# Preparing the next phase's first groups in the last turns of the phase before it (four graph-attention phases, one core)

### What is the reference?

```python
h = jnp.maximum(_layernorm(x, axis=-1), 0.0)
x = x + _L0_gnn_ref(h, adj, Wq, Wk, Wv, bv, Wo, bo)       # 12-head attention, adj as bias, output projection
h = jnp.maximum(_layernorm(x, axis=-1), 0.0)
x = x + _L1_gnn_ref(h, adj, W_left, W_right, W_lin, ...)  # 2 layers: bilinear scores, exp * adj, linear, norm, relu
h = jnp.maximum(_layernorm(x, axis=-1), 0.0)
x = x + _L2_gnn_ref(h, adj, Wl, bl, Ws, bs, Wr, br, ...)  # 2 layers: softmax(h h^T), left/self/right products, norm
h = jnp.maximum(_layernorm(x, axis=-1), 0.0)
x = x + _L3_gnn_ref(h, adj, Wq, bq, Wk, bk, Wv, bv, beta) # 12-head attention, masked by adj
return x
```

### Which lines change?

Each phase but the last now treats its own output as two further input groups: in its last turns it loads rows of groups 0 and 1 of `x_out`, takes their statistics, normalises them, and transposes group 0 into buffers that outlive the phase (`hT_hi`, `hT_lo`, `hT_whole`; the normalised group 1 stays in `xa`). It also splits three of the next phase's weights, into slots of `w_hi` and `w_lo` that are rotated by four. The next phase has no prologue for this work: VectorE raises the semaphores by memsets of one column, the consts' loads move behind the first adjacency load, and the three other weights of l1 and l2 are split inside its first unit. The first phase's prologue and the last phase's end stay as they are.

```diff
+CARRIED = 3
+def slot_of(s):
+    return (s + 4) % SLOTS
...
@@ attention_phase (l0 and l3)
-    hT_hi = sb("hT_hi", [P, KC, COLS], F32R)
-    hT_lo = sb("hT_lo", [P, KC, COLS], F32R)
+    hT_hi, hT_lo = shared["hT"]
+    hT_whole = shared["hT_whole"]
-        turn(last - 1, False, True, False)
-        turn(last, False, False, False)
+        turn(last - 1, False, True, proj)
+        turn(last, False, False, proj)
@@ sync
-        sp.dma_start(xl[:], rows(x_in, 0)).then_inc(xl_in, 16)
-        load_weights(sp, raw, own_weights, shared["w_loaded"])
+        if proj:
+            sp.dma_start(xl[:], rows(x_in, 0)).then_inc(xl_in, 16)
+            load_weights(sp, raw, own_weights, shared["w_loaded"])
...
-                sp.dma_start(xl[:], rows(x_in, i + 2)).then_inc(xl_in, 16)
+                carried = isinstance(i, int) and i + 2 >= GROUPS
+                source = rows(x_out, i + 2 - GROUPS) if carried else rows(x_in, i + 2)
+                sp.dma_start(xl[:], source).then_inc(xl_in, 16)
@@ ScalarE, projected_turn of l0
+        def next_weight(s):
+            act.wait_ge(shared["w_loaded"], shared["w_count"]["l1"])
+            nc.scalar.activation(w_hi[:, slot_of(s)], raw[:, s], ACT.Copy).then_inc(w_hi_set, 1)
...
             if ahead:
                 keys(i + 1, 0)
+            else:
+                next_weight(0)
             oT_parts(i, 0)
             if ahead:
                 queries(i + 1, 1)
+            else:
+                next_weight(1)
             oT_parts(i, 1)
...
+            else:
+                next_weight(2)
+                y_copy(i, 0)
+                normalise(i + 2, (0, 1))
+                y_copy(i, 1)
+                normalise(i + 2, (2, 3))
+                y_copy(i, 2)
+                y_copy(i, 3)
@@ bilinear_phase (l1)
@@ ScalarE, unit
+            if not tail:
+                weight(CARRIED)
...
+            if k == 2 and not ahead:
+                for s in range(CARRIED):
+                    next_weight(s)
-        weights((0,))
-        normalise((0, 0))
-        for c in range(KC):
-            hT_part(c, 0, c, False)
-        weights((1, 2))
-        normalise((0, 1))
-        weights((3, 4, 5))
@@ VectorE, unit
+            if k == 3 and not ahead:
+                for s in range(CARRIED):
+                    next_weight(s)
...
+        def handed_over(k, signal, n):
+            nc.vector.memset(handed[:, k:k + 1], 0.0).then_inc(signal, n)
@@ TensorE
-        pe.wait_ge(h_set, TILES)
-        for c in range(KC):
-            transposes(c, xl[0], c)
-        pe.wait_ge(hT_set, KC)
         unit(0, 0, True)
@@ directed_phase (l2)
@@ VectorE, unit (ScalarE has its like)
             if stats:
-                dve.wait_ge(xl_in, (u.q + 1) * 16)
-                statistics(xl)
+                q, g, x = to_normalise(u)
+                if is_last(u):
+                    dve.wait_ge(x1_in, 16)
+                else:
+                    dve.wait_ge(xl_in, q * 16)
+                statistics(x)
...
             context_norm(u, 0)
+            if carries:
+                next_weight(0)
             left_copy(u, 3)
             passed(2)
+            if carries:
+                next_weight(1)
             self_copy(u, 2)
+            if carries:
+                next_weight(2)
             self_copy(u, 3)
@@ TensorE
-        pe.wait_ge(h_set, TILES)
-        for c in range(KC):
-            transposes(c, xl, c)
         products(Unit(0, 0, 0, 0))
-        pe.wait_ge(hT_set, KC)
```

More of the change, by code:

```diff
@@ L219, in _ @@
         sp.dma_start(adj[:], rows(adj_rows, 0)).then_inc(adj_in, 16)
-        sp.wait_ge(h_set, TILES)
-        sp.dma_start(xl[:], rows(x_in, 1)).then_inc(xl_in, 16)
+        if proj:
+            sp.wait_ge(h_set, TILES)
+            sp.dma_start(xl[:], rows(x_in, 1)).then_inc(xl_in, 16)
         for t in range(TILES):
@@ L477, in plain_turn @@
                 values(i + 1, 1)
[L479 to L485, removed]
+        if proj:
+            normalise(0)
+            for t in range(TILES):
+                hT_parts(0, t)
+            weights(range(n_w))
+            normalise(1)
         act.wait_ge(consts, 32 if proj else 64)
@@ L598, in oT_parts @@
             nc.vector.tensor_tensor(lo, psP[:, :, 0:D], hi.bitcast(F32), ALU.subtract).then_inc(oT_set, 1)
-        statistics(0)
-        if not proj:
-            weights((0,))
[L603 to L609, removed]
+        if proj:
+            statistics(0)
+            shifts(0)
+            for t in range(TILES):
+                hT_parts(0, t)
+            weights(range(2))
+            statistics(1)
+            shifts(1)
+            weights(range(2, n_w))
+        else:
+            handed_over(0, hT_done, TILES)
+            handed_over(1, hT_hi_set, TILES)
+            handed_over(2, hT_set, TILES)
+            handed_over(3, h_set, 2 * TILES)
+            handed_over(4, xl_in, 2 * 16)
+            handed_over(5, var_set, 2)
+            handed_over(6, rstd_set, 2)
+            handed_over(7, nbias_set, 2)
         dve.wait_ge(consts, 32 if proj else 64)
@@ L624, in projected_turn @@
         def projected_turn(i, opening, ahead, further):
[L625 to L628, removed]
+            step.turn(i, before)
+            hT_parts(i + 1, 0)
+            hT_parts(i + 1, 1)
             maximum(i, 1)
@@ L704, in w_cols @@
         def w_cols(s, cols):
-            return tuple((lambda c, w=w: w[:, s, c, cols]) for w in (w_hi, w_lo))
+            slot = s if proj else slot_of(s)
+            return tuple((lambda c, w=w: w[:, slot, c, cols]) for w in (w_hi, w_lo))
         def h_cols(cols):
@@ L793, in projected_turn @@
             pe.wait_ge(eT_set, i * TILES + 1)
-            if ahead:
-                transposes(n, 2)
-                transposes(n, 3)
+            transposes(n, 2)
+            transposes(n, 3)
             if not opening:
@@ L838, in projected_turn @@
                 scores(n, 1)
[L839 to L842, removed]
+                pe.wait_ge(oT_set, i * 2 + 2)
+                transposes(n + 1, 0)
+                transposes(n + 1, 1)
             else:
@@ L906, in plain_turn @@
                 values(n, 1)
[L908 to L913, removed]
-        if proj:
+        if proj:
+            for t in range(TILES):
+                if t >= 2:
+                    pe.wait_ge(hT_set, t - 1)
+                transposes(0, t)
+            pe.wait_ge(hT_set, TILES)
+            pe.wait_ge(w_lo_set, Q + 1)
             queries(0, 0)
@@ L976, in sem @@
         return ctx.enter_context(nc.semaphore(f"l1_{n}"))
-    xl = [sb(f"xl{g}", [P, TILES, D]) for g in range(2)]
+    xl = [sb("xl0", [P, TILES, D]), shared["xa"]]
     xr = [sb(f"xr{g}", [P, TILES, D]) for g in range(2)]
-    hT = [(sb(f"hT{b}_hi", [P, KC, COLS], F32R), sb(f"hT{b}_lo", [P, KC, COLS], F32R)) for b in range(2)]
-    hT_whole = [sb(f"hT_whole{b}", [P, KC, COLS]) for b in range(2)]
+    hT = [shared["hT"], (sb("hT1_hi", [P, KC, COLS], F32R), sb("hT1_lo", [P, KC, COLS], F32R))]
+    hT_whole = [shared["hT_whole"], sb("hT_whole1", [P, KC, COLS])]
     m = sb("m", [P, KC, 2 * TILES, 2, NODES])
@@ L1062, in _ @@
     def _(sp):
[L1063 to L1068, removed]
         def load_adj(i, k):
@@ L1092, in _ @@
         load_adj(0, 0)
+        sp.dma_start(b_lin[:], a["L1_gnn_b_lin"].partition_broadcast(P)).then_inc(consts, 16)
+        for along, across, name in ((ln_aT, ln_a, "L1_gnn_ln_a"), (ln_bT, ln_b, "L1_gnn_ln_b")):
+            sp.dma_start(along[:], a[f"{name}T"]).then_inc(consts, 16)
+            sp.dma_start(across[:], a[name][1].partition_broadcast(P)).then_inc(consts, 16)
         load_adj(0, 1)
@@ L1121, in turn @@
                     sp.dma_start(xl[g][:], rows(x_in, 2 * i + 4 + g)).then_inc(xl_in[g], 16)
+            elif ahead:
+                sp.wait_ge(hT_done, (number(i, 4) + 2) * KC)
+                for g in range(2):
+                    sp.dma_start(xl[g][:], rows(x_out, g)).then_inc(xl_in[g], 16)
             store(i, 1)
@@ L1187, in unit @@
             ending(i, k - 1)
-            if ahead and k in (1, 2):
+            if k in (1, 2):
                 roots(i + 1, k - 1)
@@ L1212, in _, with weight, next_weight @@
         act.wait_ge(shared["w_loaded"], shared["w_count"]["l1"])
-        def weights(slots):
-            for s in slots:
-                nc.scalar.activation(w_hi[:, s], raw[:, s], ACT.Copy).then_inc(w_hi_set, 1)
+        def weight(s):
+            nc.scalar.activation(w_hi[:, slot_of(s)], raw[:, s], ACT.Copy).then_inc(w_hi_set, 1)
+        def next_weight(s):
+            act.wait_ge(shared["w_loaded"], shared["w_count"]["l2"])
+            nc.scalar.activation(w_hi[:, slot_of(s)], raw[:, s], ACT.Copy).then_inc(w_hi_set, 1)
         def normalise(q, tiles=range(TILES)):
@@ L1266, in unit @@
             m_part(i, k, 2)
+            if not tail:
+                weight(CARRIED + 1)
             ended(2)
@@ L1274, in unit @@
             passed(2)
-            if ahead and k in (2, 3):
```

(126 more changed lines are left out.)

189 lines of the change are left out of this document (92 added, 97 removed).

### Where does the old version spend its time?

The page is one execution under the profiler, slowest core; times in us unless marked ns, Lnnn a source line. Parts: engine busy times, 40 slices in busy tenths (PEclk is TensorE's granted clock), DMA queues, the critical chain, the costliest instruction groups (busy, mean ns, idle before and its releaser), DMA issues. The chain is left out here.

```text
span 2814.8 us, 78280 instructions
## 1 busy us (share of the span) xinstructions
PE 2678.5 (95%) x31118; PEld 2324.1 (83%) x31118; DVE 1767.3 (63%) x4004; ACT 1253.8 (45%) x2180; POOL 1093.0 (39%) x1081
## 2 busy tenths in 40 slices
PE   7999999987999999999949999999999969999998
PEld 5888888876888888888838888888888858888887
DVE  5777777754545545554446786777877755566564
ACT  4444444434444444444433343343433325565564
POOL 1434433432322332332232544444434343455455
PEclk9999999998999999999979999999999989999999
DMA  4222222114112211211121111111111112222221
GB/s 139 72 71 71 66 65 65 60 58 143 33 57 79 79 34 57 79 46 44 47 94 32 57 54 50 45 55 48 61 40 53 45 52 73 89 89 74 90 84 60
DMA packets 186702, 183.87 MB, mean 65 GB/s; under 512 B 79568, under 2 KB 186064, under 8 KB 186576
## 3 DMA queue, kind: packets, MB, share of 16 engines
q1 hardware_dynamic: 186576, 181.99, 21.0%
HBM read 131.61 MB, written 50.33 MB: 65 GB/s over the span
## 5 line engine op out<-in xcount | busy, mean ns | idle before, releaser
L52 PE MATMUL l_psW<-w_hi,l_hT_hi 128*128 128x384 f32 x1920 | 674.3, 351 | 1.3 <-DVE l_left L2014 0.2
L52 PE MATMUL l_psW<-w_hi,l_hT_lo 128*128 128x384 f32 x1920 | 646.9, 337 | 0.0
L52 PE MATMUL l_psW<-w_lo,l_hT_hi 128*128 128x384 f32 x1920 | 645.0, 336 | 0.0
L52 PE MATMUL l_psW<-l_hT_hi,w_hi 128*128 128x512 f32 (+1 forms) x1242 | 490.5, 395 | 11.6 <-ACT l_m L1238 3.4
L52 PE MATMUL l_psW<-l_hT_hi,w_lo 128*128 128x512 f32 (+1 forms) x1242 | 469.3, 378 | 0.0
L52 PE MATMUL l_psW<-l_hT_lo,w_hi 128*128 128x512 f32 (+1 forms) x1242 | 468.2, 377 | 0.0
L52 PEld LDWEIGHTS l_psW<-w_hi,l_hT_hi 128*128 128x128 f32 x1920 | 361.8, 188 | 35.7 <-issue 19.2
L52 PEld LDWEIGHTS l_psW<-w_lo,l_hT_hi 128*128 128x128 f32 x1920 | 362.6, 189 | 1.9
L52 PEld LDWEIGHTS l_psW<-w_hi,l_hT_lo 128*128 128x128 f32 x1920 | 361.7, 188 | 0.0
L52 PEld LDWEIGHTS l_psW<-l_hT_hi,w_hi 128*128 128x128 f32 x1242 | 235.5, 190 | 74.5 <-issue 22.1
L284 POOL TENSOR_TENSOR l_s_d<-l_s_b,l_mx 128x768 f32<-128x768 f32 x128 | 188.9, 1476 | 239.1 <-DVE l_mx L562 184.1
(11 more groups left out here) (161 smaller groups left out, 5093.5 us busy)
## 6 DMA issues: line engine op xcount, KB each, us to landing
after_l<-l_xr SPq DMA_DIRECT2D x192, 192.0 KB, 1.9
l_xl<-after_l SPq DMA_DIRECT2D x47, 768.0 KB, 4.7
l_xr<-after_l SPq DMA_DIRECT2D x32, 768.0 KB, 4.5
l_xl<-in_x SPq DMA_DIRECT2D x16, 768.0 KB, 5.2
l_xr<-in_x SPq DMA_DIRECT2D x64, 192.0 KB, 2.4
l_xr<-after_l SPq DMA_DIRECT2D x64, 192.0 KB, 2.3
out_x<-l_xr SPq DMA_DIRECT2D x64, 192.0 KB, 2.2
l_adj<-in_adj SPq DMA_DIRECT2D x48, 128.0 KB, 2.3
```

Source lines behind the costliest of these rows:

```text
L52: last = nc.tensor.matmul(out, lhs[a](c), rhs[b](c), start=(m == 0), stop=(m == n - 1))
```

### How long did it take before?

| | kernel before |
|---|---|
| median of three runs | 2819.17 us |
| the profiled execution | 2816.55 us, span 2814.8 us |
| TensorE matmul (PE) busy | 2678.5 us (95%) |
| VectorE (DVE) busy | 1767.3 us (63%) |
| ScalarE (ACT) busy | 1253.8 us (45%) |
| GpSimd (POOL) busy | 1093.0 us (39%) |

### What happened to the run time?

New time over old: 0.9862, so faster.

The changed kernel took 2778.61 us (median of four runs, 2776.63 to 2786.02), the kernel before 2819.8 us; the ratio is 0.9862 with a 95% interval of 0.985 to 0.9874. That is faster by 41 us, or 1.4%; the forecast was 2770 us within 2760 to 2782.

A forecast was written before the change was run, and what follows sets the result against it. The prediction took TensorE (95% busy) to bound the kernel, losing mostly between phases: 59 us won at the starts less 12 us at the ends, net 47 us and a little more for holes, gives 2770 us, range 2760 to 2782.

The forecast's parts named there:

- 59 us won at three phase starts: Starts of l1, l2 and l3: taking the prologues away wins 20.2, about 21 and 15.7 us, plus 2 us in l1.
- l1's and l3's: Starts of l1 and l3: first projections need nothing loaded after the block's start, so 20.2 and 15.7 us go nearly whole.
- a fuller first unit: First unit of l1: no longer held up by a whole group's normalisation on ScalarE, it may give 2 us.
- The term for l2's start: Start of l2: of 32.4 us before delta's transposes, an estimated 11 us remain, so about 21 us go.
- The term for the last turns: Ends of l0, l1 and l2: added transposes, splits and a group's normalisation cost 4, 3 and 5 us, together 12 us.
- holes that take up the transposes: Last turns: where holes take up the transposes, the net gain is a little more than 47 us.
- The other side of the forecast: Last turns: loads of rows just stored or in-order split waits cost 21 us each, 63 us, giving 2823 us; slower 0.02.

### Why was the prediction right, and which of its terms were off?

**The main cause is as forecast: the prologues were pure waiting, and the change took them off the path.** The forecast was 59 us won at three phase starts, where each phase had loaded, normalised and transposed its first rows and split its weights before TensorE could project, less 12 us for doing that work in the last turns of the phase before: 2770 us. The kernel went from 2819.8 to 2778.6 us. In the kernel before, TensorE's first projection came 20.2 us after the block's start in l1 and 15.7 us in l3; in the kernel after both come after 0.04 us, while the busy times of all engines stayed within 5 us. Measured at each phase's first exponential (an instruction that stands once in each unit of work of l1 and l2, and in l3 too), by its distance from the block's start, the gain is 23.4 us in l1, 17.4 us in l2 and 17.2 us in l3: 58.0 us, where the prediction had 59 us for the three starts. That this sum came out so near is partly luck: l2's part was 3.6 us too large, and l1's and l3's (22.2 us with 2 us for a fuller first unit, and 15.7 us) were 1.2 and 1.5 us too small. How much of the gain is the chain of the rows (load, statistics, normalisation, transposes) was tested at one boundary. With only the three splits of l3 put back to its start, its first projection moved from 0.04 to 2.7 us, against 15.7 us with the whole prologue; the rest, 13 us, is put down to the rows by subtraction, and at the other boundaries the two were not parted.

**The term for l2's start was too large, 21 us against 17.4 us.** In l2 the first work that had to wait for the prologue is the transposes of delta (the masked scores), 32.4 us after the block's start. The prediction allowed 11 us until then; they came after 15.0 us. VectorE and the others wait for all seven loads of constants before the first unit, and the last landed 12.9 us after the block's start, 7.2 us after its own issue. With that wait moved behind the first delta, the transposes came after 7.8 us and l2 took 850.0 us instead of 854.5 to 855.8 us (single executions; the kernel's median, 2777.3 us, can't be told from the change's).

**The term for the last turns was too large, 12 us against 5.8 us.** The prediction took 4, 3 and 5 us for the ends of l0, l1 and l2. l0 grew by 3.0 us in all, the end of l1 by 1.3 and that of l2 by 1.5 us. VectorE, on which the most was laid in l2, had room: with l3's splits taken out of l2's last units, l2 was no shorter (854.9 us against 854.5 and 855.8 us). For l0 the small value is partly luck: with the same code of l0 in four further kernels, it grew by 4.5, 5.3, 5.5 and 6.7 us.

**The step that was missing: work that starts sooner needs its next loads sooner.** 12.4 us of the starts' gain were given back within the first units, 5.3 us in l1 and 7.1 us in l2 (of the lead of 23.4 us in l1 18.1 us were left, and of the 17.4 us in l2 10.3 us). The prediction counted the moved work and not the order of SyncE's loads. SyncE, whose program only issues loads and stores, waits until the phase has done its own splits (three of its six weights, the other three were split in the phase before) and then reloads the raw weights, and the rows or adjacency of the next units stand behind that. Before, the last of six splits in l2 was done 30 us after the block's start and the second unit needed its adjacency only 59 us after it. Now the third split ends about 39.6 us after the start, because it was put near the first unit's end, and the second unit is ready for its adjacency at 43 us. VectorE waited 4.8 us for it, and in l1 13.3 us for a group of rows. TensorE stood 4.9 and 3.5 us for that, and its granted clock fell. Here are two stretches of l1 in the kernel after (from and to, length, busy us and instructions of TensorE, its weight loads, VectorE, ScalarE and GpSimd, then the granted clock, the DMA share and GB/s):

```profile
678.36:683.36 5.00, 1.55 (x9) 1.23 (x8) 4.63 (x14) 0.00 (x0) 2.83 (x3) 0.99 0.01 5
683.36:688.36 5.00, 5.00 (x25) 4.35 (x24) 3.17 (x7) 0.42 (x1) 0.00 (x0) 0.67 0.10 24
```

A short wait costs its own length and then more at the lower clock (a row's 0.50 is 1.2 GHz, its 1.00 is 2.4 GHz): a mean of 0.67 over 5 us is work worth 1.7 us lost. In l2 the 5 us right after its wait stood at 0.66, as much again. Over the whole stretch from the first exponential to the third the two parts add up. For the same matmuls TensorE was busy 50.1 us in l1 against 48.2 us before, and 53.3 us in l2 against 51.2 us: 4.0 us of slower work. It stood idle 3.6 us against 0.2, and 6.0 us against 1.1: 8.4 us of waiting. Together they are the 12.4 us given back.

This cause is shown, not argued. With the reload merely put behind those loads, and every split where the change had it, the kernel took 2765.8 us against 2778.6 us beside it on the same chip. The waits on TensorE were gone, and the first units ran at the pace of the kernel before (48.3 us from the first to the third exponential of l1, 51.8 us in l2). With the order kept but the third split done early, so that the queue's wait ended sooner, it took 2767.0 us. Both undo the same wait in different ways, and the splits themselves cost next to nothing. The bytes of the weights had a part in l1's wait: the rows behind them took 8.6 us to land, and 5.6 us where they went ahead of them. By themselves they cost TensorE little: with the third split early the rows took 9.6 us to land, and the first units of l1 still ran within half a microsecond of the pace before. How the wait in the change divides between late issue and slow landing stays open; both come from standing behind the weights.

The sum as measured is thus 58.0 us at the starts, less 12.4 us given back in the first units, less 5.8 us at the ends: 39.8 us, against 40.0 us between the two spans (l3 gained another 0.6 us after its first exponential, and l2 lost 0.4 us between its third and its last). The ends, taken 6 us too high, and the missing term of 12 us partly cancelled; with 2 us that the prediction added for holes that take up the transposes, and 1 us at the starts, the forecast missed by 9 us. So the forecast came near by two errors of opposite sign as well as by its mechanism, and the range held by 3 us.

The other side of the forecast, a hold-up by loads of rows just stored or by splits waited for in the last turns, did not come about: the three ends together grew by 5.8 us, not 63 us. Waits in the order of an engine's program did cost time, but at the phases' starts.

### What carries over to other kernels?

When a prologue is taken away, walk through the programs of the engines that only issue loads: what was far ahead of its user before is measured against the new, earlier user, and a load for the distant future with a wait in front of it should stand behind every load for the near future (here worth 12.8 us). Put a wait for constants at their first use, not at the block's start. Read the gain from a marker that recurs in every unit (here the exponential) rather than from the first instruction only: the distance curve shows at once what is won, where it is given back, and by how much.

The Trainium skill, page "DMA: Bandwidth & Descriptors", section "Rules for kernel authors", says to issue a DMA early, compute, and wait on its semaphore late. The runs agree: waiting later for the constants brought the first delta's transposes from 15.0 to 7.8 us after the block's start, although the total moved by no more than its noise.

### What did the runs show of the hardware?

The end of l0 is the same code in the kernel after and in all five experiments, and yet l0 took 633.4 us in the kernel after and 633.4 us when it was run again, 635.6 with the weights' reload later, 635.8 with the third split early, 637.0 with the constants waited for later and 634.8 with the splits back in l3. The granted clock differs. These are three stretches of 5 us in the last turn of l0, in the kernel after:

```profile
610.00:615.00 5.00, 2.30 (x102) 2.12 (x102) 4.93 (x9) 3.41 (x4) 1.68 (x2) 1.00 0.16 44
615.00:620.00 5.00, 2.58 (x24) 2.30 (x17) 3.84 (x13) 1.91 (x3) 2.94 (x3) 0.84 0.00 0
620.00:625.00 5.00, 5.00 (x26) 5.00 (x26) 4.20 (x4) 4.34 (x7) 1.88 (x1) 0.82 0.02 3
```

And here are the same stretches where the constants are waited for later:

```profile
610.00:615.00 5.00, 3.17 (x19) 2.33 (x15) 4.93 (x9) 1.61 (x3) 2.16 (x3) 0.50 0.13 39
615.00:620.00 5.00, 4.12 (x102) 3.83 (x102) 2.64 (x12) 1.79 (x2) 2.95 (x3) 0.50 0.02 3
620.00:625.00 5.00, 3.11 (x13) 2.97 (x13) 2.05 (x4) 3.24 (x4) 0.00 (x0) 0.50 0.00 0
```

TensorE has gaps in this turn in both: from 605 to 610 us it was busy 3.44 and 3.46 us of 5. From 605 us to its last matmul of l0 it was busy 15.4 us in the kernel after and 19.8 us where the constants are waited for later, for the same code, so the 3.6 us go with slower work and not with longer waits. In the same order the mean granted clock from 610 to 615 us was 1.00, 1.00, 0.76, 0.50, 0.50 and 0.80: the two shortest l0 have the full clock there, though the order of the others is not strict. What tips it was not found. The Trainium skill, page "TensorE: Matmul & The Clock Gate", section "Part 1: The HAM clock gate", says that the gate lets through half or all of the pulses by how busy TensorE has been; the rows agree as to the two levels, for 0.50 and 1.00 are the only values that hold over several stretches. A difference of 2 or 3 us between two versions of such a kernel is therefore better judged phase by phase than by the total.

In these runs loads were slower to land behind others. The group of rows (768 KB) issued behind six weights in l1 took 8.6 us to land, against a median of 4.7 us for that load over the whole kernel and 5.6 us with the reload behind it. The last of the seven loads of constants (192 KB, 1.5 MB in all) was used 7.2 us after its issue.
